# VectorE's small operations of an attention step, placed one at a time between the half units of the score stream

**Profile.** One profiled execution on the slowest core, in us unless ns is written; L12 is line 12 of the kernel. 1 busy time (PEld: TensorE's weight loads), 2 busy tenths in 40 slices (PEclk: granted clock), 3 DMA queues, 4 the chain that ended last, 5 costly groups with the idle time before them and its releaser, 6 DMA issues. The chain is left out here.

```text
span 672.4 us, 12740 instructions
## 1 busy us (share of the span) xinstructions
PE 622.2 (93%) x4252; PEld 287.8 (43%) x4252; DVE 520.9 (77%) x1454; ACT 509.8 (76%) x597; POOL 219.5 (33%) x292
## 2 busy tenths in 40 slices
PE   7898997889999999989999999999998789999997
PEld 7687873223332222223332333233232346666664
DVE  4776688488989888889989999989997756555542
ACT  4776733678999999889999999999898755555543
POOL 5534040053044035036016116215200324444430
PEclk9998998599999999999999999999999989999999
DMA  8998996648877877687777776776764231334101
GB/s 247 334 307 318 288 350 180 150 128 215 200 217 191 195 202 196 177 206 190 184 217 183 196 218 176 197 210 192 188 163 120 81 104 62 111 111 105 39 31 62
DMA packets 80560, 121.74 MB, mean 181 GB/s; under 512 B 21606, under 2 KB 35302, under 8 KB 80495
## 3 DMA queue, kind: packets, MB, share of 16 engines
q10 hardware_dynamic: 37760, 66.61, 36.7%
q1 hardware_dynamic: 42606, 54.29, 27.5%
q0 software_dynamic: 128, 0.03, 0.0%
HBM read 78.26 MB, written 29.88 MB: 161 GB/s over the span
## 5 line engine op out<-in xcount | busy, mean ns | idle before, releaser
L907 DVE CUSTOM_DVE_ANT_0 late<-ps,bias_q 128x512 f32<-128x512 f32 x512 | 329.7, 683 | 47.6 <-PE ps L1134 40.5
L751 ACT ACTIVATE p_sb<-ps 128x1024 f32<-128x1024 f32 x256 | 251.8, 1022 | 41.7 <-PE ps L1181 26.2
L1194 PE MATMUL ps<-p_sb,v_all 128*17 128x512 f32 x1024 | 138.7, 615 | 7.6 <-ACT p_sb L751 5.9
L592 ACT ACTIVATE ps<-seed_t 128x1024 f32<-128x1024 f32 x123 | 126.5, 1029 | 19.6 <-issue 13.6
L1181 PE MATMUL ps<-q_st,k_st 51*128 51x512 f32 x512 | 123.7, 478 | 18.0 <-ACT ps L592 9.3
L1134 PE MATMUL ps<-k_st,q_st 49*128 49x512 f32 x512 | 126.5, 489 | 6.2 <-DVE mx L907 3.3
L1134 PEld LDWEIGHTS ps<-k_st,q_st 49*128 49x128 f32 x512 | 49.6, 187 | 130.1 <-DVE mx L907 111.2
L1181 PEld LDWEIGHTS ps<-q_st,k_st 51*128 51x128 f32 x512 | 48.8, 187 | 92.4 <-issue 50.2
L1166 PE MATMUL ps<-turn,ident 96*32 96x512 bf16 x1024 | 80.5, 392 | 1.7 <-ACT p_sb L751 1.7
L513 POOL TENSOR_TENSOR o_turned<-o_turned,o_recip 128x256 f32<-128x256 f32 x32 | 19.9, 623 | 179.9 <-DVE o_recip L947 179.9
L819 ACT ACTIVATE hT<-ps,b_col 128x512 f32<-128x512 f32 x64 | 39.6, 690 | 18.1 <-PE ps L1255 18.1
(11 more groups left out here) (114 smaller groups left out, 867.2 us busy)
## 6 DMA issues: line engine op xcount, KB each, us to landing
bias_q<-xattn_relative_bias_dram ACTq DMA_DIRECT2D x56, 256.0 KB, 5.2
qk_parts_dram<-even_parts SPq DMA_DIRECT2D x8, 1024.0 KB, 6.9
k_st<-qk_parts_dram ACTq DMA_DIRECT2D x64, 128.0 KB, 2.9
seed_t<-in_bias_turned_dram ACTq DMA_DIRECT2D x32, 256.0 KB, 3.4
values_dram<-o_sb SPq DMA_DIRECT2D x32, 256.0 KB, 2.4
q_st<-qk_parts_dram SPq DMA_DIRECT2D x58, 128.0 KB, 4.0
turn<-late ACTq DMA_DIRECT2D x32, 192.0 KB, 3.9
turn<-parts_even ACTq DMA_DIRECT2D x28, 192.0 KB, 4.0
```

What stands on the lines that cost most here:

```text
L592: return nc.scalar.activation(dst, src, ACT.Identity)
L751: nc.scalar.activation(p_sb[:, n % RING], ps[:, bank:bank + 2, :], ACT.Exp).then_inc(exp_done, 1)
L907: nc.vector.tensor_tensor_reduce(out=t_sb[:, s, :], in0=ps[:, score_bank(j), :], in1=bias_q[:, h % 2, qt, :], scale=1.0, scalar=LOWEST, op ...
L1194: ins = nc.tensor.matmul(ps[VW * g:VW * g + VC, O_BANK, :], v_all[:, h, TT * b + kt, :], p_sb[:, ORDER.index((kt, pair)), s, :], start=(k ...
```

**Timings so far.**

| what | value |
|---|---|
| time, median of 3 runs | 668.62 us (667.99 to 669.01) |
| the profiled execution: its own time, its span | 674.27 us, 672.4 us |
| TensorE busy | 622.2 us, 93% |
| VectorE busy | 520.9 us, 77% |
| ScalarE busy | 509.8 us, 76% |
| GpSimd busy | 219.5 us, 33% |
| from 300 to 340 us: TensorE, VectorE, ScalarE busy of 40.00 us | 37.38, 35.69, 37.12 us |
| granted TensorE clock from 300 to 340 us | 1.00 |

**Reference program.**

```python
q, k, v = heads(layernorm(x) @ Wq.T + bq), heads(ctx @ Wk.T + bk), heads(ctx @ Wv.T + bv)
scores = einsum('bhqd,bhkd->bhqk', q, k) / sqrt(16) + relative_bias      # (8, 16, 512, 512)
attn = softmax(where(mask[:, None, None, :], scores, -inf), axis=-1)
x = x + tanh(g_xattn[0]) * (einsum('bhqk,bhkd->bhqd', attn, v) merged @ Wo.T + bo)
x = x + tanh(g_ffn[0]) * (gelu((layernorm(x) @ U1) @ V1 + b1) @ U2 @ V2 + b2)
```

**Patch.**

`bias_scores` may now be called for one half of a unit. In the main loop `turn_m` stands between the two halves of the first unit of period 0 of a step (before: behind both units), `read_values` between the two units of period 1 (before: behind both), `invert_sums` between the halves of the second unit of period 2 (before: right behind `read_values`, in period 1), and `turn_values` between the two units of period 3 (before: behind both units of period 2). The order of every other engine is as it was.

```diff
-            def bias_scores(i):
+            def bias_scores(i, halves=(0, 1)):
                 e, qt, pair = i // 8, i % 8 // 2, i % 2
                 h = head(e)
-                if half_of(e) == 0 and pair == 0:
+                if half_of(e) == 0 and pair == 0 and halves[0] == 0:
                     dve.wait_ge(bias_in[h % 2][qt], 16 * (h // 2 + 1))
-                if i % 8 == 0 and e >= 2:
+                if i % 8 == 0 and e >= 2 and halves[0] == 0:
                     dve.wait_ge(m_low, e - 1)
-                for s in range(2):
+                for s in halves:
...
             for w in range(PERIODS - 8):
-                for i in (2 * w + AHEAD, 2 * w + AHEAD + 1):
-                    bias_scores(i)
+                i, e = 2 * w + AHEAD, w // 4 - 1
+                bias_scores(i, (0,))
                 if w and w % 4 == 0:
-                    turn_m((2 * w + AHEAD) // 8 - 1)
-                if w >= 5 and w % 4 == 1:
-                    read_values(w // 4 - 1)
-                    invert_sums(w // 4 - 1)
-                if w >= 6 and w % 4 == 2:
-                    turn_values(w // 4 - 1)
+                    turn_m(i // 8 - 1)
+                bias_scores(i, (1,))
+                if w % 4 == 1 and e >= 0:
+                    read_values(e)
+                if w % 4 == 3 and e >= 0:
+                    turn_values(e)
+                bias_scores(i + 1, (0,))
+                if w % 4 == 2 and e >= 0:
+                    invert_sums(e)
+                bias_scores(i + 1, (1,))
```

**Effect.** The edit cost 1.4% of the run time.

| kernel | median | lowest to highest | ratio to the kernel before on the same chip, 95% interval |
|---|---|---|---|
| before | 668.54 us | 667.99 to 669.01 us | |
| changed | 684.87 us | 675.89 to 687.16 us | 1.0144 (1.0073 to 1.0215) |
| changed, measured again on another chip | 678.83 us | 675.61 to 686.01 us | 1.0133 (1.0084 to 1.0182), before at 670.20 us |

The change made the kernel slower by 1.3 to 1.4%.

What follows compares the result with a forecast made beforehand. The prediction took a tightly coupled TensorE, VectorE and ScalarE loop of some 13 us a step as the bound, ScalarE closest to its limit. A 13 us gain less 10.5 us cost, about -2.5 us, gave 666.1 us, range 659 to 674.

Steps and rivals of the forecast that it cites:

- The step on the cost: Late reciprocal delays GpSimd's multiplication and split some 2 us; VectorE stands 1.1 us, losing 0.75 us in 14 steps, 10.5 us.
- The step on the gain: Early read of the values and early turn of the maxima together win 0.45 us a step over 30 steps, 13 us.
- The early read: Values read between period 1's two units: next step's first weigh is no longer held; 0.3 us won a step.
- The early turn of the maxima: Maxima turned up to 2 us earlier: ends most of their DMA wait, 10.9 us, worth perhaps 0.15 us a step to ScalarE.
- The net: Whole kernel: -13 + 10.5, about -2.5 us, so 666.1 us; faster 0.50, within 0.2% 0.13, slower 0.37.
- The prediction's own way to the other side: Both delays reach TensorE's next score unit in full: 14 steps lose 1.2 us each, 16.8 against 13, 672.4 us; slower 0.37.

**Why the prediction was wrong.**

The prediction was 666.1 us, a gain of 13 us less a cost of 10.5 us, with a range up to 674 us. The change measured 1.3 to 1.4% slower, at medians of 684.87 and 678.83 us.

**Main cause.** VectorE stands (is idle and waits) for GpSimd in 14 of the 28 attention steps between 150 and 520 us. The change moved the reciprocal of the sums some 2 us later and the turn of the maxima almost 2 us earlier. GpSimd works in order: its multiplication waits for the reciprocal, the second part of a bias split follows it, and the taking of the maxima follows that. So GpSimd delivers the maxima later while VectorE asks for them sooner. The trace of the changed kernel has VectorE waiting 13.2 us in 14 times for them between 150 and 520 us, where the kernel before has 0.6 us. With GpSimd's split moved behind the maxima, and VectorE's order the very same as in the changed kernel, that wait is 0.6 us again and the kernel takes 666.53 us instead of 678.83 us on one chip: 12.3 us, about the whole of the stands. At like granted clock the difference is 11 to 13 us (666.41 us at 0.976 against 677.8 us, the mean of four at 0.974 to 0.979; 670.4 us, the mean of six at 0.969 to 0.973, against 683.11 us at 0.970). Taking away either half of the collision is enough to lose the slowdown: with the reciprocal put back alone the kernel took 671.31 us, with the turn of the maxima put back alone 671.15 us, against 671.77 us for the kernel before. The page "TensorE: Matmul & The Clock Gate" of the Trainium skill, in "Architectural detail: the array is 16× 32×32, not 1× 128×128", says that the queues of ScalarE and VectorE are strictly first in, first out, and GpSimd's too for each of its Q7 cores; the trace agrees, since GpSimd took the maxima at 321.13 us, right behind the split, although VectorE's last half of the step had ended at 319.65 us.

**The step on the cost held in its mechanism and was a little low in size.** It said that GpSimd had only 0.69 us to spare, that VectorE would stand about 1.1 us in 14 steps, and that 0.75 us of each would be lost, 10.5 us. Measured: 14 stands of 13.2 / 14 = 0.94 us, and 12.3 us between the kernels with and without them, so that nearly the whole of each stand reached the end.

**The step on the gain failed; it was sized at 13 us and measures 3 to 6.** With the stands taken away by GpSimd's order the kernel is at 0.9912 of the kernel before, 5.9 us of 670.20 (3.7 us by the medians); GpSimd's new order may have a part of its own in this, which was not run. With the reciprocal put back it is at 0.9961, 2.6 us of 671.77, with an interval that reaches 1.0006. Its two parts:

- The early read was to win 0.3 us a step, 9 us in all: 0.6 us idle of TensorE before the next step's first multiplication with the values, less what the delayed score unit takes back. This is the term that failed most. Moved alone, with the reciprocal, the read gave a ratio of 0.9968, 2.1 us, with an interval that reaches 1.0006. The 0.6 us were read in one step and counted for 30; the trace of the kernel before has them in 11 of 28 steps, 5.8 us in all. And the idle time did not go, it moved: with the read early, TensorE stood 8.3 us in 28 times, 0.3 us each, ahead of the score unit whose bank VectorE frees only after the read, where the kernel before has no such row. ScalarE's wait for turned scores stayed at 12.7 us, after 13.7. So the step took TensorE's idle time before one multiplication for time of the loop, without asking how often it stands there and whether ScalarE's wait would get shorter by it.
- The early turn of the maxima was to end the wait for their DMA. It did, from 10.9 us in 16 times to 0.8 us in 2. What this alone is worth was not run by itself. The kernel with the turn put back (0.9991) and the one with GpSimd's order changed (0.9912) both have no stands and differ in the turn and in GpSimd's order, 3 us by their medians and 5 us by the ratios; the prediction had 0.15 us a step, 4.5 us, so this term is not shown to be off.

**The net therefore has the other sign.** By the medians on one chip a gain of 3.7 us against a cost of 12.3 us gives 8.6 us slower, 678.83 us against 670.20 us. At equal clock it is some 6 us: between 0.974 and 0.980 the changed kernel averages 677.4 us and the kernel before 671.0 us. The prediction's own way to the other side, the stall passed on whole, gave 672.4 us: right in its sign and in that nearly all of a stand is lost. Its cost of 16.8 us was above the 12.3 us measured; it came out too low because it was set against the same 13 us of gain.

**What the prediction left out is the clock.** In 4 of 10 executions of the changed kernel the granted clock of TensorE was 0.964 or less, and these took 682.80 to 687.16 us; no execution of the kernel before was under 0.968 in 42. A mean clock of 0.98 also holds time at the lower of the two levels, 1.2 instead of 2.4 GHz, in every kernel, mostly at the start of the attention (0.50 to 0.58 from 112 to 136 us in the kernel before). The two profiled executions of the changed kernel show such stretches later too. The second profile, of an execution of 686.01 us, shows one of them (the stretch in us, its length, the busy times and numbers of instructions of TensorE, its weight loads, VectorE, ScalarE and GpSimd, then the granted clock, the DMA share and GB/s):

```profile
286.00:290.00 4.00, 3.16 (x26) 0.85 (x24) 4.00 (x12) 2.58 (x3) 0.00 (x0) 1.00 0.84 193
290.00:294.00 4.00, 3.45 (x16) 0.87 (x20) 0.77 (x5) 3.46 (x4) 0.00 (x0) 0.55 0.93 204
294.00:298.00 4.00, 4.00 (x22) 0.98 (x14) 3.29 (x10) 2.25 (x3) 0.62 (x1) 0.50 0.43 120
298.00:302.00 4.00, 4.00 (x24) 1.41 (x24) 2.04 (x8) 1.95 (x3) 1.48 (x4) 0.50 0.49 141
```

TensorE was busy 3.16 of 4 us ahead of the fall, and the step with this stretch took 19.22 us where the others in the same place of their group take 12.5 to 15.2. What the lower clock cost can be estimated from two executions, one at 0.980 with a span of 674.0 us and one at 0.955 with 685.3 us. The time at half clock, two times what is missing from 1, times the span, rises by this from 27 to 62 us, 35 us more, and the time rose by 11.3 us, 0.3 us for each. The page "TensorE: Matmul & The Clock Gate" of the Trainium skill, in "Terms", puts the penalty at about the throttled time times one minus the clock's share, which at 1.2 GHz is half of it. The measured share is smaller. That the stands cause the falls is not shown. With the reciprocal put back there were no stands, and the clock was still 0.961 to 0.981, with half of ten executions at 0.970 or less; with GpSimd's new order it was 0.969 to 0.984. It stays open why the new order of VectorE meets the lower clock more often.

**What to carry to other kernels.**

Moving an operation to a gentler place on one engine also moves everything that another engine does behind it in its own order: look up what follows the consumer in that engine's queue, how much idle time it had (here 0.69 us), and who is asked earlier for what comes last in that queue. Two moves can collide: with either the later producer or the earlier consumer taken back the kernel was level with the kernel before, and together they cost 12 us. A wait that is read in one step is to be counted over all of them before it is multiplied: 0.60 us stood in 11 of 28 steps. An idle gap of an engine inside a loop of three engines is no gain until the row of the engine that sets the pace (here ScalarE's wait for turned scores) gets shorter with it.

**What the runs showed of the hardware.**

The granted clock of TensorE can differ by 0.025 between executions of one and the same kernel on one core (0.955 to 0.980), and the time by 11 us with it, although the kernel keeps TensorE busy for 377.2 of 404 us of the attention (136 to 540 us, in the execution at 0.980). So a difference of less than 2% between two versions of this kernel is to be read at equal granted clock.
